# Three weight buffers in place of two, and a shorter queue of exponentials in attention, in a transformer layer on 8 cores

### What is the reference?

```python
def ffn(x, A, B, Wr, br):                      # 8 experts of rank 16
    scores = 8 * softmax(einsum('bsd,hd->bsh', x, Wr) + br)
    low = einsum('bsd,hrd->bshr', x, A)
    return 2 * einsum('bshr,hor,bsh->bso', low, B, scores)

def attn(h, Wq, Wo, kv_cache, block_table):    # 32 heads of 128, 8 KV heads
    q = rope(heads(h @ Wq))
    K, V = gather(kv_cache, block_table)       # 8192 keys, each KV head serves 4 heads
    p = softmax(q @ K.T / sqrt(128))
    return merge(p @ V) @ Wo

x = x + 0.5 * ffn(layernorm(x), ...)           # x: (2, 4096, 4096) f32
x = x + attn(layernorm(x), ...)
x = x + 0.5 * ffn(layernorm(x), ...)
```

### What does the change do?

- `WB` has three halves of 2,048 columns in place of two (4,096 to 6,144 columns), taken in turn by all users: `wb_slot()` gives the next one, and each has its own semaphore for each DMA queue.
- To make room in SBUF, `PS4` has 6 tiles in place of 8 (`NPS`), and the rope's buffer `UR` goes; `MB` stands in for it.
- With three pairs of tiles in `PS4`, a group is flushed when more than 2 are pending, where it was more than 3.

```diff
-NPS = 8
+NPS = 6
...
-        WB = sb("WB", [128, 4096], BF16)
+        WB = sb("WB", [128, 6144], BF16)
...
-        UR = sb("UR", [128, CH], F32)
...
+        WBSEM = [sWB0, sWB1, sWB2]
+        WSSEM = [sWS0, sWS1, sWS2]
+        wb_hc = [0]
+
+        def wb_slot():
+            s = wb_hc[0] % 3
+            wb_hc[0] += 1
+            return s
...
                 dv_u = DV.add(
                     (lambda rb_=rb_: lambda v: v.tensor_tensor(
-                        UR[:, :], BNK[rb_], RPS[:, :], ALU.mult))(),
-                    waits=[(sPE, pe_rot), free.get(("ur",))], inc=sDV)
+                        MB[:, :], BNK[rb_], RPS[:, :], ALU.mult))(),
+                    waits=[(sPE, pe_rot), free.get(("mb",))], inc=sDV)
...
                     dghalf = []
+                    dslots = []
                     for hh in range(2):
-                        wsem = sWB0 if hh == 0 else sWB1
+                        sl_ = wb_slot()
+                        wsem = WBSEM[sl_]
                         dg_cb = GP.add(
-                            (lambda i=i, hh=hh: lambda g: g.dma_start(
-                                WB[:, hh * 2048:(hh + 1) * 2048]
+                            (lambda i=i, hh=hh, sl_=sl_: lambda g: g.dma_start(
+                                WB[:, sl_ * 2048:(sl_ + 1) * 2048]
                                 .rearrange("p (j m) -> p j m", j=16),
                                 wq_d.rearrange("(j p) m -> p j m", p=128)
                                 [:, hh * 16:(hh + 1) * 16, i * 128:(i + 1) * 128]))(),
-                            waits=[free.get(("wb", hh))], inc=wsem, inc_amt=16)
+                            waits=[free.get(("wb", sl_))], inc=wsem, inc_amt=16)
                         dghalf.append((wsem, dg_cb))
+                        dslots.append(sl_)
...
                     if j == 15:
-                        free[("wb", 0)] = (sPE, pe_q)
-                free[("wb", 1)] = (sPE, pe_q)
+                        free[("wb", dslots[0])] = (sPE, pe_q)
+                free[("wb", dslots[1])] = (sPE, pe_q)
...
-                        if len(pending) > 3:
+                        if len(pending) > 2:
                             flush_group(pending.pop(0))
```

More of the change, by code:

```diff
@@ L101, in build_program @@
         ("sPCI", "sPCOq", "sPCOo", "sWS0", "sWS1"))
+    sWB2, sWS2 = Sem("sWB2"), Sem("sWS2")
     DMAS = [sW0, sWB0, sWB1, sIN, sRP, sXL, sST,
-            sPCI, sPCOq, sPCOo, sWS0, sWS1] + sKT + sVT
+            sPCI, sPCOq, sPCOo, sWS0, sWS1, sWB2, sWS2] + sKT + sVT
     PE, AC, DV, GP, SY = (Stream(n) for n in
@@ L321, in emit_FFN @@
             bthalf = []
+            btslot = []
             for hh in range(2):
-                wsem = sWB0 if hh == 0 else sWB1
+                sl_ = wb_slot()
+                wsem = WBSEM[sl_]
                 dg_bt = GP.add(
-                    (lambda hh=hh: lambda g: g.dma_start(
-                        WB[:, hh * 2048:(hh + 1) * 2048],
+                    (lambda hh=hh, sl_=sl_: lambda g: g.dma_start(
+                        WB[:, sl_ * 2048:(sl_ + 1) * 2048],
                         bt_d[:, hh * 2048:(hh + 1) * 2048]))(),
-                    waits=[free.get(("wb", hh))], inc=wsem, inc_amt=16)
+                    waits=[free.get(("wb", sl_))], inc=wsem, inc_amt=16)
                 bthalf.append((wsem, dg_bt))
+                btslot.append(sl_)
             obank = [0, 1, 6, 7]
@@ L339, in emit_FFN @@
                 pe_o = PE.add(
-                    (lambda i=i, b=b, hh=hh: lambda t: t.matmul(
+                    (lambda i=i, b=b, sl_=btslot[hh]: lambda t: t.matmul(
                         BNK[b],
-                        WB[:, hh * 2048 + (i % 16) * 128:
-                              hh * 2048 + (i % 16) * 128 + 128],
+                        WB[:, sl_ * 2048 + (i % 16) * 128:
+                              sl_ * 2048 + (i % 16) * 128 + 128],
                         lowp, start=True, stop=True))(),
@@ L354, in emit_FFN @@
             free[("ps4", 0)] = (sPE, pe_last)
-            free[("wb", 0)] = (sPE, pe_half[0])
-            free[("wb", 1)] = (sPE, pe_half[1])
+            free[("wb", btslot[0])] = (sPE, pe_half[0])
+            free[("wb", btslot[1])] = (sPE, pe_half[1])
         def emit_QT(c, dv_xn, cb_pre):
@@ L381, in rope_tail @@
                     (lambda i=i: lambda v: v.tensor_tensor(
-                        tile(QC, i), G0[:, :], UR[:, :], ALU.add))(),
+                        tile(QC, i), G0[:, :], MB[:, :], ALU.add))(),
                     waits=[(sDV, dv_t), (sDV, dv_u)], inc=sDV)
-                free[("ur",)] = (sDV, po_qt[i])
+                free[("mb",)] = (sDV, po_qt[i])
                 free[("g0",)] = (sDV, po_qt[i])
@@ L388, in emit_QT @@
                 if i == 0 and cb_pre is not None:
-                    dghalf = cb_pre
+                    dghalf, dslots = cb_pre
                 elif c > 0:
                     dghalf = []
+                    dslots = []
                     for hh in range(2):
-                        wsem = sWS0 if hh == 0 else sWS1
+                        sl_ = wb_slot()
+                        wsem = WSSEM[sl_]
                         dg_cb = AC.add(
-                            (lambda i=i, hh=hh: lambda sc: sc.dma_start(
-                                WB[:, hh * 2048:(hh + 1) * 2048]
+                            (lambda i=i, hh=hh, sl_=sl_: lambda sc: sc.dma_start(
+                                WB[:, sl_ * 2048:(sl_ + 1) * 2048]
                                 .rearrange("p (q e) -> p q e", q=2),
@@ L399, in emit_QT @@
                                 .rearrange("q p e -> p q e")))(),
-                            waits=[free.get(("wb", hh)), pco_done.get("q")],
+                            waits=[free.get(("wb", sl_)), pco_done.get("q")],
                             inc=wsem, inc_amt=16)
                         dghalf.append((wsem, dg_cb))
+                        dslots.append(sl_)
                 else:
                     dghalf = []
+                    dslots = []
                     for hh in range(2):
-                        wsem = sWB0 if hh == 0 else sWB1
+                        sl_ = wb_slot()
+                        wsem = WBSEM[sl_]
                         dg_cb = GP.add(
-                            (lambda i=i, hh=hh: lambda g: g.dma_start(
-                                WB[:, hh * 2048:(hh + 1) * 2048]
+                            (lambda i=i, hh=hh, sl_=sl_: lambda g: g.dma_start(
+                                WB[:, sl_ * 2048:(sl_ + 1) * 2048]
                                 .rearrange("p (j m) -> p j m", j=16),
@@ L423, in emit_QT @@
                     pe_q = PE.add(
-                        (lambda i=i, j=j, b=b: lambda t: t.matmul(
+                        (lambda i=i, j=j, b=b, sl_=dslots[0 if j < 16 else 1]:
+                         lambda t: t.matmul(
                             BNK[b],
-                            WB[:, (0 if j < 16 else 2048) + (j % 16) * 128:
-                                  (0 if j < 16 else 2048) + (j % 16) * 128 + 128],
+                            WB[:, sl_ * 2048 + (j % 16) * 128:
+                                  sl_ * 2048 + (j % 16) * 128 + 128],
                             tile(XN, j), start=(j == 0), stop=(j == DT - 1)))(),
@@ L606, in emit_WO @@
                             .rearrange("q p e -> p q e")))(),
-                        waits=[free.get(("wb", hh)), pco_done.get("o")],
+                        waits=[free.get(("wb", sl_)), pco_done.get("o")],
                         inc=wsem, inc_amt=16)
                     dghalf.append((wsem, dg_cb))
+                    dslots.append(sl_)
                 b = i % 2
@@ L625, in emit_WO @@
                     if j == 15:
-                        free[("wb", 0)] = (sPE, pe_o)
-                free[("wb", 1)] = (sPE, pe_o)
+                        free[("wb", dslots[0])] = (sPE, pe_o)
+                free[("wb", dslots[1])] = (sPE, pe_o)
                 pe_last = pe_o
@@ L667, in build_program @@
             cb_pre = []
+            cb_pre_slots = []
             for hh in range(2):
-                wsem = sWB0 if hh == 0 else sWB1
+                sl_ = wb_slot()
+                wsem = WBSEM[sl_]
                 cb_pre.append((wsem, GP.add(
-                    (lambda hh=hh: lambda g: g.dma_start(
-                        WB[:, hh * 2048:(hh + 1) * 2048]
+                    (lambda hh=hh, sl_=sl_: lambda g: g.dma_start(
+                        WB[:, sl_ * 2048:(sl_ + 1) * 2048]
                         .rearrange("p (j m) -> p j m", j=16),
@@ L675, in build_program @@
                         [:, hh * 16:(hh + 1) * 16, 0:128]))(),
-                    waits=[free.get(("wb", hh))], inc=wsem, inc_amt=16)))
+                    waits=[free.get(("wb", sl_))], inc=wsem, inc_amt=16)))
+                cb_pre_slots.append(sl_)
+            cb_pre = (cb_pre, cb_pre_slots)
             dv_xn = emit_LN(c)
```

### What did one profiled run look like?

How to read it: one execution, slowest core, us unless ns; L and a number is a source line. 1 busy time by engine, 2 the same in 40 slices (tenths; PEclk the granted TensorE clock), 3 DMA queues, 4 the chain that set the end, 5 groups by cost and what they waited for, 6 DMA issues and landing times.

```text
span 5417.2 us, 47155 instructions; the slowest of 8 cores (5363.6 to 5417.2 us)
## 1 busy us (share of the span) xinstructions
PE 4055.6 (75%) x17224; PEld 1691.1 (31%) x17224; DVE 679.9 (13%) x937; ACT 2343.8 (43%) x2193; POOL 858.2 (16%) x850
## 2 busy tenths in 40 slices
PE   3556679999999998860000535899999999999885
PEld 0112234444444443320000101334444444444331
DVE  3521110000000000010000435330000000000015
ACT  0000038888888884000000000008888888888000
POOL 4521111111111111011111545100000000000004
PEclk9678889999999999985555555999999999999995
DMA  3178876556665566764444221540222102220332
GB/s 75 16 62 72 79 86 82 73 80 84 88 86 76 81 83 116 161 140 72 72 72 72 57 81 20 140 128 1 32 32 32 24 9 32 32 32 1 124 125 70
DMA packets 660859, 378.58 MB, mean 70 GB/s; under 512 B 553120, under 2 KB 553120, under 8 KB 660640
## 3 DMA queue, kind: packets, MB, share of 16 engines
q0 software_dynamic: 553440, 174.22, 31.4%
q10 hardware_dynamic: 51680, 99.63, 6.1%
q1 hardware_dynamic: 55520, 101.74, 5.3%
HBM read 465.83 MB, written 83.89 MB: 101 GB/s over the span
## 4 chain that ended last, share of the span: by engine, by line
PE 55%; DMA 28%; POOL 8%; issue 5%; ACT 3%; DVE 1%; SPq 1%; POOLq 0%; ACTq 0%; DVEq 0%
PE pl L541 14%; PE pc L553 14%; DMA PCB<-wq 12%; PE psB L513 7%; PE psA L513 7%; DMA wqb<-PCB 6%; PE psA L424 6%; DMA WB<-wq 5%; POOL SQr L202 4%; PE psA L619 3%; POOL XN L260 2%; PE pl L217 2%; DMA WB<-wob 2%; DMA WB<-wqb 2%; POOL TTr L256 2%
## 5 line engine op out<-in xcount | busy, mean ns | idle before, releaser
L520 ACT ACTIVATE PS<-psA,CST 128x1024 bf16<-128x1024 f32 x1024 | 1140.4, 1114 | 974.5 <-PE psA L513 968.2
L553 PE MATMUL pc<-PS,VT 128*128 128x512 bf16 x4096 | 1559.5, 381 | 0.0
L541 PE MATMUL pl<-PS,ONES 128*128 128x512 bf16 x4096 | 1559.4, 381 | 0.0
L520 ACT ACTIVATE PS<-psB,CST 128x1024 bf16<-128x1024 f32 x1024 | 1140.0, 1113 | 172.2 <-PE psB L513 172.2
L424 PE MATMUL psA<-XN,WB 128*128 128x512 bf16 x2048 | 534.4, 419 | 256.0 <-DMA WB<-wq 172.4
L238 ACT ACTIVATE G<-RSD,CST 128x512 f32<-128x512 f32 x6 | 4.3, 722 | 1569.2 <-DVE RSD L232 1569.2
L217 PE MATMUL pl<-SQr,ONES 128*128 128x512 bf16 x192 | 112.1, 584 | 742.0 <-POOL SQr L202 742.0
L513 PE MATMUL psA<-QC,KT 128*128 128x512 bf16 x2048 | 613.2, 381 | 22.6 <-ACT PS L520 22.6
L513 PE MATMUL psB<-QC,KT 128*128 128x512 bf16 x2048 | 609.7, 379 | 21.1 <-ACT PS L520 15.7
L553 PEld LDWEIGHTS pc<-PS,VT 128*128 128x128 bf16 x4096 | 402.1, 98 | 487.5 <-issue 7.5
L541 PEld LDWEIGHTS pl<-PS,ONES 128*128 128x128 bf16 x4096 | 401.8, 98 | 487.2 <-issue 6.7
(11 more groups left out here) (57 smaller groups left out, 1496.2 us busy)
## 6 DMA issues: line engine op xcount, KB each, us to landing
WB<-wob ACTq DMA_DIRECT2D x128, 512.0 KB, 4.0
WB<-wq POOLq DMA_DIRECT2D x66, 512.0 KB, 7.8
KT<-kt POOLq DMA_DIRECT2D x64, 512.0 KB, 6.4
VT<-vt POOLq DMA_DIRECT2D x64, 512.0 KB, 9.5
PCB<-wo POOLq DMA_DIRECT2D x128, 256.0 KB, 4.6
wob<-PCB SPq DMA_DIRECT2D x128, 256.0 KB, 2.0
PCB<-wq POOLq DMA_DIRECT2D x128, 256.0 KB, 4.6
wqb<-PCB SPq DMA_DIRECT2D x128, 256.0 KB, 2.0
```

The costliest lines, as they stand in the source:

```text
L520: (lambda slot=slot, big=big: lambda sc: sc.activation(PS4[:, slot * CH:(slot + 2) * CH], big[:, :], AF.Exp, bias=CST[:, 0:1], scale=ISQ))(),
L541: (lambda lb=lb, slot=slot, t=t, j=j: lambda tt: tt.matmul(BNK[lb], ONES[:, :], PS4[:, (slot + t) * CH:(slot + t + 1) * CH], start=(j == 0 ...
L553: (lambda g=g, j=j, slot=slot, t=t, cb=cb: lambda tt: tt.matmul(BNK[cb], VT[:, j * 128:(j + 1) * 128], PS4[:, (slot + t) * CH:(slot + t + ...
```

### What were the times without the change?

| | before |
|---|---|
| time, median of 2 runs | 5409.57 us (5405.04 to 5414.1) |
| the profiled execution | 5418.73 us, span 5417.2 us |
| busy: TensorE (PE) / ScalarE (ACT) | 4055.6 us (75%) / 2343.8 us (43%) |
| busy: GpSimd (POOL) / VectorE (DVE) | 858.2 us (16%) / 679.9 us (13%) |
| TensorE idle in L424 (query projection), for `WB<-wq` | 172.4 us |
| TensorE idle in L619 (output projection), for `WB<-wob` | 82.0 us |
| TensorE idle in L513 (scores), psA and psB | 22.6 and 21.1 us |

### What was predicted before the run?

With a third buffer, transfers were to bound the first query projection. The terms -60 + 5 - 24 - 18 - 10 = -107 gave 5302 us, another 10 for the wait after normalisation 5292 us, range 5262 to 5345.

### What happened to the run time?

Change in run time: -3.0%.

The kernel became faster, and by more than the predicted range allowed for: a median of 5252.01 us against 5412.37 us, a ratio of 0.9701 with a 95% interval of 0.9676 to 0.9726.

What follows compares the result with a forecast made beforehand.

Steps and rivals of the forecast that it cites:

- first query projection: First chunk's query projection: a third buffer leaves it bound by transfers, 380 us instead of 440, so 60 us less.
- two attentions: Attention in both chunks: shorter drain at eight key groups each, about 0.7 us apiece, 10 us less in all.
- second output projection: Last output projection: 18 us taken away from the 21.5 us of waiting for wob.
- second query projection: Second chunk's query projection: 24 us taken away from the 25.7 us of waiting for wqb.
- first output projection: First chunk's output projection: gains nothing, as TensorE then stands still 560 us until GpSimd issues the last precast transfer.
- shorter queue of exponentials: Attention with two pending groups instead of three: the flush of n-2 finds its data ready, so no wait is added.
- feared wait of each flush: Attention, way to slower: each flush waits for the exponential, 0.15 us in 2048 groups, +307, about 5600 us; slower 0.03.
- the DMA share read as work to be done: First query projection: 0.82 x 440 = 361 us of DMA work, at 95% share 380 us, so 60 us less.
- the early refill: After the first normalisation: a shorter wait because the third buffer is already full, another 10 us less.
- The 5 us that the keys and values were to take back: Behind the first query projection: key and value loads queue behind the same transfers and cost about 5 us.

### Why was the prediction too cautious?

The main cause of the gain is the third weight buffer in the first query projection. With two buffers a refill could be issued only when its half had been read, and on average one was under way: 62 halves took 454 us (291.5 to 745.5), 7.3 us each, and a refill took 7.8 us from issue to landing. With three buffers two were under way: 62 halves in 372 us, 6.0 us each, with refills of 11.6 us. The DMA rate rose from 76 to 94 GB/s. With this stage alone put back on two buffers, the kernel took 0.9873 of the time before, where the whole change takes 0.9701: some 93 us of the 160. In that series the stage took 467 us with two buffers and, in a kernel with three there, 370 us.

The Trainium skill (DMA: Bandwidth & Descriptors, section "Anatomy of one DMA — SWDGE (gpsimd) path") says that a DMA has a constant part, mostly waiting for the confirmation of its last byte, beside the part that grows with its bytes. The kernel before agrees that there is a constant part: 256 KB of the precast landed in 4.6 us and 512 KB of a refill in 7.8 us, which leaves 7.8 - 2 x 3.2 = 1.4 us that does not grow. This is an estimate, since the two were measured in different stretches; what the constant part consists of, no run here shows.

The prediction was 5292 us, with 5262 to 5345; the kernel came out at 5252, since the gain was 160 us and not 120. By the stages of the two profiles it was 164.9 us, where the forecast's sum had 117. The first query projection gave 16.5 us more than forecast, the two attentions 11.0 and the second output projection 7.7; the second query projection gave 1.0 less. Another 13.8 us came from the precast of Wq (GpSimd's cast of the matrix into a bf16 copy, behind which TensorE waits), for which the sum had no term. Without these the kernel would have come out at some 5266 us, just inside the range.

**What was right.** The sign; that the first projection carries half of the gain and passes it on through attention and the precast chain; that the first output projection gains nothing at the end (with it alone on two buffers it took 283 us and not 224, and the precast behind which TensorE waits took 988 against 993 us); and that the shorter queue of exponentials costs nothing (alone it gave 0.9954, with the interval 0.9938 to 0.9970), so that the feared wait of each flush, 307 us in all, did not come.

**A hit with luck in it.** For the second query projection the forecast was 24 us of the 25.7 us of waiting, and the stage gained 23.0. But in the profiled core only 25.7 - 7.6 = 18.1 us of waiting went; the rest is time that the waits had hidden, as in the third failed step below. Two errors cancelled.

**The first failed step: the DMA share read as work to be done.** The prediction took 0.82 of 440 us, 361 us, as the least that the transfers need, and 380 us at 95% as the stretch's new length: 60 us less. Once the refills set the pace, the stage became 81 us shorter in the profiled core (from the end of the first wait for a refill to the last matmul, 303.5 to 745.5 us before and 302.2 to 663.4 us after). In the changed kernel the share was 1.12 of 368 us, 412 us of packet time for the same weights: packets overlap and stretch, so the share is neither a fraction of a capacity nor a floor. The rate is what shows how far it could go, and the trace of the kernel before had it: the DMA view of 292:740, in 40 slices,

```profile
GB/s 70 38 79 52 57 80 94 94 91 71 53 67 91 50 59 95 82 57 83 95 61 78 57 85 95 93 76 58 67 81 94 79 71 62 74 92 94 73 47 125
```

swings between 38 and 95 GB/s before its last slice, in which the first keys and values are loaded too. At 95 GB/s the 33.8 MB of this stretch would have taken some 356 us of the 448, an estimate of 92 us less; the changed kernel ran at 94. That the transfers do bound the new stage was shown: with 14 of 32 matmuls left out it took 361 us against 370 us with all of them in the same series.

Seen from TensorE, the wait for refills fell by 172.4 - 109.8 = 62.6 us in the profiled core, and the stage by 82. The rest lies in the matmuls: the granted clock of the stage was 0.84 before and 0.87 after, and a matmul was recorded with 442 and 419 ns in the mean, so more of them ran at the upper of the two levels, 2.4 GHz. A matmul at the lower level starts the next one 0.427 us later and not 0.216, and is recorded with 634 ns and not 379; 23 ns less in the mean of 1,024 is thus about 1024 x 0.023 x 0.211 / 0.255 = 19 us. This divides the gain and is no second cause: where the transfers set the stage, time that the matmuls save turns into waiting.

**The second: the early refill.** The prediction took another 10 us for a shorter wait after the normalisation, since the third buffer would already be full. It was not: GpSimd issues its refill behind its own work on the normalisation, at 290.7 us together with the next two. The timelines (start, duration, instruction, idle before), before and then GpSimd and TensorE after:

```profile
303.45 9.26 PE L424 MATMUL psA<-XN,WB 128*128 128x512 bf16 x32 [10.73 <-DMA WB<-wq]
```

```profile
290.70 3.50 POOL L424 DMA_DIRECT2D WB<-wq  x3
```

```profile
302.20 6.53 PE L442 MATMUL psA<-XN,WB 128*128 128x512 bf16 x16 [10.28 <-DMA WB<-wq]
```

The wait is 10.3 us where it was 10.7, so this term brought 0.4 us and hid half of the first error. The 5 us that the keys and values were to take back did not show either: in the profiled core of neither kernel does the first attention wait for them.

**The third: idle time before matmuls taken as the whole loss.** For the second output projection the prediction had 18 us, from 21.5 us of waiting; it gained 25.7. A matmul is recorded with 0.379 us, while the next starts after 0.216 us. So every pause begins with 0.16 us in which the last matmul still counts as busy. 33 waits hide 33 x 0.163 = 5.4 us, and in the profiled core the stage's loss was 21.5 + 5.4 = 27 us before and 4.5 + 0.2 after: 22 of the 23.8 us that it gained there.

**The fourth: attention.** The forecast was 10 us for both chunks, the measured gain 8.6 and 12.4 us. The shorter queue saves the second pause at each change of key head, 0.57 us, where the estimate was 0.7; but in the kernel before the clock fell after several of them, which is told below.

**What stays open.** The precast of Wq was 13.8 us shorter in the changed kernel's profile. No part of the change was found to cause it; other kernels with the first output projection on two buffers had 986 and 988 us. It is as large as the differences between executions. Why the same three-buffer stage took 397 us in one profile and 370 us in another, at 94 and 104 GB/s, was not looked into; the second was of another series, in which the kernel before was faster too. Whether a fourth buffer would raise the rate further was not tried.

### What carries over to other kernels?

Before a streaming stage is called bound by its transfers or by its matmuls, divide the time from issue to landing by the time per refill: here 7.8 / 7.3, one refill under way, and one more buffer was worth some 93 us of 160. Don't take a DMA share below 1 for a bound; take the best rate that slices or runs of the same transfer show, here 95 GB/s where the mean was 76. Before a refill is counted as early, look at what its queue has to do first. A buffer behind which another engine sets the end, as in the first output projection here, can be left small.

### What did the runs show of the hardware that had not been expected?

Two pauses of TensorE in close succession, recorded with 1.59 and 0.41 us, were often followed by several matmuls at half the clock; the first pause alone was not. In the kernel before, at the change of key head at 1427 us (timeline; start, duration, instruction, idle before):

```profile
1426.91 0.59 PE L513 MATMUL psB<-QC,KT 128*128 128x512 bf16 x2
1429.10 0.59 PE L513 MATMUL psA<-QC,KT 128*128 128x512 bf16 x2 [1.59 <-ACT PS L520]
1430.10 0.59 PE L513 MATMUL psB<-QC,KT 128*128 128x512 bf16 x2 [0.41 <-ACT PS L520]
1430.53 0.38 PE L541 MATMUL pl<-PS,ONES 128*128 128x512 bf16 x1
1430.75 0.47 PE L553 MATMUL pc<-PS,VT 128*128 128x512 bf16 x1
1431.01 0.63 PE L541 MATMUL pl<-PS,ONES 128*128 128x512 bf16 x1
1431.44 0.63 PE L553 MATMUL pc<-PS,VT 128*128 128x512 bf16 x1
1431.87 1.06 PE L513 MATMUL psA<-QC,KT 128*128 128x512 bf16 x2
```

In the changed kernel, at the same kind of place:

```profile
1003.54 0.59 PE L531 MATMUL psB<-QC,KT 128*128 128x512 bf16 x2
1005.73 0.59 PE L531 MATMUL psA<-QC,KT 128*128 128x512 bf16 x2 [1.59 <-ACT PS L538]
1006.16 0.38 PE L559 MATMUL pl<-PS,ONES 128*128 128x512 bf16 x1
1006.38 0.38 PE L571 MATMUL pc<-PS,VT 128*128 128x512 bf16 x1
```

Before, a second pause follows the first, and from 1430.75 to 1434.38 nine matmuls started 0.4 us apart on average where 0.216 is usual: 1.7 us lost. The granted clock of the windows 1425:1430, 1430:1435 and 1435:1440 was

```profile
1425.00:1430.00 5.00, 3.10 (x14) 1.08 (x12) 0.69 (x1) 3.28 (x5) 0.00 (x0) 1.00 1.33 183
1430.00:1435.00 5.00, 4.90 (x15) 1.89 (x16) 0.00 (x0) 3.08 (x3) 1.88 (x3) 0.66 0.29 50
1435.00:1440.00 5.00, 5.00 (x25) 2.26 (x24) 0.00 (x0) 4.39 (x4) 0.70 (x1) 1.00 1.20 156
```

so it fell to 1.2 GHz for part of the middle one. In the profiled core this followed four of the seven changes of key head in the first attention, and its start; in the changed kernel, with one pause of the same 1.59 us and no second one, none of the seven. Seven second pauses of 0.57 us and five low stretches of about 1.7 us are 12.5 us, and that core's first attention became 12.4 us shorter (1368.5 to 1356.1). On all eight cores and in both chunks, the granted clock fell after 60 of the 112 changes of key head in the kernel before, and after none of 112 in the changed kernel. With the attention part of the change alone, and two weight buffers as before, it fell after none of 112 either, so the shorter queue is what keeps the clock up. That it does so by removing the second pause is read from these rows; a second pause was not put in or taken out by itself, and why the clock did not fall after the other 52 is open.
